# Order of the first tiles in an attention and FFN kernel: tile 0 first, transposes of tiles 1 to 4 inside the product one tile ahead

### What is the reference?

```python
xn = layernorm(x)                                  # x: 2048 tokens x 1024, over the last axis
# attention: 32 heads of 32, causal, ALiBi slopes
qkv = clip(einsum("bsd,ed->bse", xn, Wqkv), -8, 8)
q, k = layernorm(q) * q_w + q_b, layernorm(k) * k_w + k_b
probs = softmax(causal(q @ k.T * 32 ** -0.5 + alibi))
attn = einsum("bsd,ed->bse", probs @ v, Wout)
# feed-forward with a binarized weight
W = mean(abs(weight_real), axis=1) * sign(weight_real)
out = x + attn + einsum("bsi,oi->bso", xn, W) + bias
```

### What does the change do?

The load of tile 2 is issued after the fourth block of the FFN weight instead of after the sixth. GpSimd prepares tile 2 between the magnitude and the sum of block 1, ahead of its wait for all signs. ScalarE finishes tile 0 alone, makes signs 0 to 2, copies tile 0's transposes out and only then normalizes tile 1; tile 1's copy follows the last sign. VectorE takes tile 0 to the end ahead of tile 1's low part. On TensorE the transposes of tile 1 lie inside product 0, behind its fourth step, and those of tiles 2, 3 and 4 inside products 1, 2 and 3, behind the fifth step; before, tile 2's lay behind the seventh step of product 1, tile 3's behind the sixth of product 2, and tile 4's between products 2 and 3. The steady loop begins with tile 4 and is followed by tile 14.

```diff
--- before.py
+++ after.py
@@ -415,7 +415,7 @@
             load_x(1, 1, 0)
             for j in range(KT):
                 sp.dma_start(wf[:, j, :], wffn_t[j * P:(j + 1) * P, :]).then_inc(wf_ld[j], 16)
-                if j == KT - 3:
+                if j == KT // 2 - 1:
                     load_x(2, 0, 1)
             load_x(3, 1, 1)
             for t in range(2):
@@ -592,10 +592,12 @@
             pool.sem_inc(abs_done, 1)
             pool.wait_ge(sign_done, 2)
             magnitude(1)
+            f_step(2, 0)
             sum_up(1)
             pool.wait_ge(sign_done, KT)
             for i in range(1, NT // 2 - 1):
-                f_step(i * 2, 0)
+                if i > 1:
+                    f_step(i * 2, 0)
                 magnitude(i + 1)
                 f_step(i * 2 + 1, 1)
                 sum_up(i + 1)
@@ -721,15 +723,14 @@
 
             act.wait_ge(ones_set, 1)
             nc.scalar.activation(table, ones[:, 0:1], ACT.Sign)
-            for t in range(2):
-                normalize_x(t, t, 0)
+            normalize_x(0, 0, 0)
             for j in range(KT):
                 act.wait_ge(wf_ld[j], 16)
                 nc.scalar.activation(wsl[F][:, j, 0, :], wf[:, j, :], ACT.Sign).then_inc(sign_done, 1)
-                if j == 1:
+                if j == 2:
                     xt_high(0, 0)
-                if j == 4:
-                    xt_high(1, 1)
+                    normalize_x(1, 1, 0)
+            xt_high(1, 1)
             normalize_x(2, 0, 1)
             for t in range(2):
                 split_hi(Q, t, t, 0)
@@ -909,17 +910,17 @@
             for t in range(2):
                 dve.wait_ge(x_ld[t], 16)
                 statistics(t, t, lambda: None)
-            for t in range(2):
-                x_low(t, t)
+            x_low(0, 0)
             xt_low(0, 0)
-            xt_low(1, 1)
             dve.wait_ge(x_ld[0], 32)
             statistics(2, 0, lambda: None)
+            x_low(1, 1)
+            xt_low(1, 1)
             dve.wait_ge(x_ld[1], 32)
             statistics(3, 1, lambda: None)
+            x_low(2, 0)
             for t in range(2):
                 split_lo(Q, t, t, 0)
-            x_low(2, 0)
             f_out(0, 0, 0)
             xt_low(2, 0)
             with dve.Fori(1, NT // 2 - 1) as j:
@@ -1113,16 +1114,23 @@
                 pe.wait_ge(xtl_out, ready(t))
                 block_product(F, t, p, between)
 
-            for t in range(2):
-                turn_x(t, t)
+            def signs_or_turn(k):
+
+                if k == 3:
+                    turn_x(1, 1)
+                pe.wait_ge(sign_done, k + 2)
+
+            turn_x(0, 0)
             pe.wait_ge(sign_done, 1)
-            f_product(0, 0, lambda k: pe.wait_ge(sign_done, k + 2))
-            f_product(1, 1, lambda k: turn_x(2, 0) if k == KT - 2 else None)
-            f_product(2, 0, lambda k: turn_x(3, 1) if k == KT - 3 else None)
-            with pe.Fori(1, NT // 2 - 1) as j:
-                for t, p in ((j * 2 + 1, 1), (j * 2 + 2, 0)):
+            f_product(0, 0, signs_or_turn)
+            for t in range(1, 4):
+                f_product(t, t % 2, lambda k: turn_x(t + 1, (t + 1) % 2) if k == 4 else None)
+            with pe.Fori(2, NT // 2 - 1) as j:
+                for t, p in ((j * 2, 0), (j * 2 + 1, 1)):
                     turn_x(t + 1, 1 - p)
                     f_product(t, p)
+            turn_x(NT - 1, 1)
+            f_product(NT - 2, 0)
             pe.wait_ge(ones_set, 1)
             pe.wait_ge(asum_done, KT)
             for c in range(2):
```

### What does the profiler show before the change?

One profiled execution on the slowest core, in us unless ns is written; L12 is line 12 of the kernel. 1 busy time (PEld: TensorE's weight loads), 2 busy tenths in 40 slices (PEclk: granted clock), 3 DMA queues, 4 the chain that ended last, 5 costly groups with the idle time before them and its releaser, 6 DMA issues.

```text
span 1312.7 us, 35664 instructions
## 1 busy us (share of the span) xinstructions
PE 1286.6 (98%) x14628; PEld 634.2 (48%) x14628; DVE 806.7 (61%) x1811; ACT 509.6 (39%) x1018; POOL 574.4 (44%) x360
## 2 busy tenths in 40 slices
PE   5999999999999999999999999999999999999998
PEld 3455444444444444444355555555555555444443
DVE  4665378788777772114688888888888887011111
ACT  6544011111111110000067777778777777600000
POOL 5553000000000000000047777777777777797664
PEclk9999999999999999999999999999999999999999
DMA  6555122222222227922123334444433331344443
GB/s 241 173 173 204 66 58 80 76 74 74 76 77 78 78 81 161 219 72 72 41 55 88 88 91 90 99 98 97 103 91 86 87 91 37 115 153 145 144 147 126
DMA packets 167718, 137.97 MB, mean 105 GB/s; under 512 B 116273, under 2 KB 132785, under 8 KB 167346
## 3 DMA queue, kind: packets, MB, share of 16 engines
q1 hardware_dynamic: 68020, 99.55, 25.1%
q10 hardware_dynamic: 99566, 36.50, 12.3%
HBM read 93.42 MB, written 42.21 MB: 103 GB/s over the span
## 4 chain that ended last, share of the span: by engine, by line
PE 96%; DVE 1%; DMA 1%; ACT 1%; POOL 1%; issue 0%; SPq 0%; DVEq 0%; ACTq 0%; POOLq 0%
PE ps L1085 59%; PE ps L1155 10%; PE ps L1210 10%; PE ps L1233 9%; PE ps L1239 3%; PE ps L1213 2%; PE ps L1074 1%; PE ps L1243 1%; PE ps L1252 1%; DMA arena<-in_x 0%; POOL arena L651 0%; DMA arena<-arena 0%; ACT arena L793 0%; PE ps L1162 0%; DVE ps L988 0%
## 5 line engine op out<-in xcount | busy, mean ns | idle before, releaser
L1085 PE MATMUL ps<-arena 128*128 128x512 f16 x3584 | 784.2, 380 | 0.3 <-ACT arena L708 0.3
L1085 PEld LDWEIGHTS ps<-arena 128*128 128x128 f16 (+1 forms) x3584 | 348.4, 98 | 423.4 <-issue 12.3
L793 ACT ACTIVATE arena<-ps 128x512 f32<-128x512 f32 (+3 forms) x768 | 332.5, 499 | 121.2 <-PE ps L1213 68.6
L988 DVE CUSTOM_DVE_ANT_0 ps<-ps,arena 128x128 f32<-128x128 f32 (+3 forms) x512 | 238.7, 519 | 37.6 <-PE ps L1155 37.2
L1210 PE MATMUL ps<-arena 128*32 128x512 f16 (+3 forms) x3072 | 254.4, 327 | 3.4 <-DVE arena L940 1.4
L1155 PE MATMUL ps<-arena 127*32 127x512 f16 (+3 forms) x3072 | 235.4, 328 | 0.2
L641 POOL TENSOR_TENSOR arena<-arena 128x2048 f32<-128x2048 f32 (+1 forms) x48 | 202.6, 4220 | 37.4 <-ACT arena L793 35.0
L651 POOL TENSOR_TENSOR arena<-arena 128x1536 f32<-128x1536 f32 (+1 forms) x32 | 93.8, 2932 | 254.8 <-PE ps L1233 182.9
L992 DVE TENSOR_REDUCE arena<-ps 128x1 f16<-128x512 f32 x256 | 166.8, 689 | 47.4 <-PE ps L1155 47.4
L564 POOL TENSOR_TENSOR small<-small 128x1 f32<-128x1 f32 x48 | 19.5, 406 | 382.8 <-DVE small L876 381.1
L1233 PE MATMUL ps<-arena 128*32 128x512 f32 (+3 forms) x1536 | 159.6, 486 | 0.5 <-issue 0.3
(11 more groups left out here) (55 smaller groups left out, 843.6 us busy)
## 6 DMA issues: line engine op xcount, KB each, us to landing
arena<-in_x SPq DMA_DIRECT2D x32, 512.0 KB, 5.2
arena<-in_wqkv_t SPq DMA_DIRECT2D x48, 256.0 KB, 6.1
base_scr<-arena SPq DMA_DIRECT2D x16, 512.0 KB, 3.0
v_scr<-arena SPq DMA_DIRECT2D x16, 512.0 KB, 2.9
arena<-r_scr SPq DMA_DIRECT2D x32, 256.0 KB
arena<-base_scr SPq DMA_DIRECT2D x16, 512.0 KB, 4.2
out_dram<-arena SPq DMA_DIRECT2D x16, 512.0 KB, 6.1
arena<-v_scr ACTq DMA_DIRECT2D x14, 512.0 KB, 4.2
```

Source lines behind the costliest of these rows:

```text
L793: nc.scalar.activation(slot(c)[:, j, :], ps[:, TRB[x % RB], 0:w], ACT.Exp, scale=SCALE).then_inc(exp_done, 1)
L988: ins = nc.vector.tensor_tensor_reduce(tile, tile, mnat[:, HALF - width:HALF], scale=-1.0, scalar=3e38, op0=ALU.add, op1=ALU.min, accum_ou ...
L1085: ins = nc.tensor.matmul(dst[c], lhs(k, a), wparts[:, k, b, c * HALF:(c + 1) * HALF], start=(k == 0 and (a, b) == order[0]), stop=(k == KT ...
```

### How fast was the old version?

| what | value |
|---|---|
| median of 3 runs | 1314.6 us (1312.99 to 1315.31) |
| the profiled execution | 1314.75 us, its span 1312.7 us |
| TensorE matmuls busy | 1286.6 us, 98% of the span |
| VectorE, GpSimd, ScalarE busy | 806.7, 574.4, 509.6 us |
| chain that ended last | PE 96%; DVE, DMA, ACT and POOL 1% each |
| TensorE waiting for L893 (`x_low`), first 150 us | 16.3 us in 3 waits, longest 11.4 us |
| TensorE waiting for L708 (`xt_high`), first 150 us | 0.3 us, once |
| two Sign activations of ScalarE from 14.05 us | 1.99 us |

### What did the forecast say?

TensorE bounds the first 55 us except at two places, and its end sets the time. 1.7 + 0.9 + 0.5 = 3.1 us, or 4.9 with the clock kept; 4.1 taken, giving 1310.5 us, range 1308.5 to 1313.3.

### Did it help?

New time over old: 0.9977, so close to no change.

The changed kernel takes 1310.96 us in the median (14 runs, 1310.23 to 1312.71), the kernel before 1314.57 us in as many runs beside it (1310.73 to 1317.09). The ratio is 0.9977, 95% interval 0.9968 to 0.9986: 3.6 us faster. The profiled execution has a span of 1309.4 us (before: 1312.7). The times of the kernel before spread over 6.4 us, those of the changed one over 2.5 us; the experiments come back to this.

A forecast was written before the change was run, and what follows sets the result against it.

The forecast's parts named there:

- The start of product 0: TensorE's first product: starts near 14.2 instead of 17.14 us, ends at 24.1 instead of 25.8; 1.7 us saved, 1.1 if clock rises late.
- The wait moves and shrinks: The 2.69 us wait for tile 4's low part becomes about 1.8 us ahead of tile 5's transposes; saves 0.9 us.
- small waits around product 2: TensorE's short waits around product 2 in the first stage: another 0.5 us saved.
- The clock: kept: Behind the wait for tile 4: 1.8 us more saved if the shorter gap leaves the clock up.
- The sum to the end: Whole kernel: 3.1 us, or 4.9 with the clock kept, nearly all reaching the end; 4.1 taken.
- the two places: Where TensorE is not the bound in the first 55 us: product 0's start (1.7 us) and tile 4's wait (0.9 us).
- The way it could have ended slower: Weight blocks behind tile 2's load stop product 0 at its signs; two 4.5 us gaps, 1318 us; chance of slower 0.04.

### Why was the prediction right, and where its numbers differ?

**The main cause.** The change saves time in the first 55 us of TensorE's work, and the largest part of the saving is idle time taken out of it. TensorE's idle time between its first transposes and product 4 falls from 5.16 to 3.04 us: it waits 1.16 instead of 2.22 us ahead of product 0, a wait of 0.25 us ahead of product 2 is gone, and the wait behind tile 3 or 4 is 1.88 instead of 2.69 us. The comparison that leaves the fall of the clock out is with the kernel before with 12 idle-filling matmuls in its 2.69 us wait: nothing is ready earlier there and no run shows a fall of the clock (8 of 11 have a mean clock of 1.000). Against it, on the same chip, the changed kernel starts product 4 2.49 us earlier, ends 2.5 us earlier, and is 2.65 us faster in the median (1310.94 against 1313.59 us; the ratios to the kernel before, 0.9970 to 0.9988 and 0.9990 to 1.0008, do not overlap). Part of that lead, some 0.8 us by the spacing of matmuls, is the first rise of the clock, at 19.3 instead of 20.9 us; the other 1.7 us are the idle time. Whether the change brings the rise earlier is not shown.

The second, smaller part is the fall to 1.2 GHz behind the last wait, which part of the executions of the kernel before have and none of the changed kernel's shows. In one execution it is worth 1.63 us. In the medians it is not seen clear of noise: the kernel with the wait filled is 0.6 us faster than the kernel before, but the interval of their ratio, 0.9990 to 1.0008, holds 1. The medians of the changed kernel and the kernel before differ by 3.6 us (ratio 0.9977) in one comparison and 3.3 us (0.9979) in the other.

**The start of product 0: right, by a term left unsaid.** The prediction put it at 14.2 us and the product's end at 24.1 instead of 25.8, saving 1.7 us. It started at 14.49, and the lead in the middle of product 1 was 1.63 us. But idle time removed while the clock is low is worth only half: the same matmuls take 0.43 us there and 0.22 behind the rise. So the 1.06 us less of waiting are worth about 0.5 us, and some 1.2 us come from the first rise of the clock, at 18.5 us instead of 20.9. The prediction named 20.93 us as the rise; with that, its own figures (16 matmuls from 14.2 us, tile 1's transposes, 16 matmuls) end at 25.3 us and save 0.5. Its 24.1 needs a rise near 18.4 us, which it did not state or argue. That it came at 18.5 is in part luck, as it differs by execution: 18.5 us in one profile of the changed kernel, 19.3 in another, where the first 16 matmuls of product 0 took 5.58 and 6.02 us. The Trainium skill, "TensorE: Matmul & The Clock Gate" (Part 1, "What's actually happening"), says that the same kernel shows different numbers of slow matmuls from run to run. These two profiles agree.

**The wait moves and shrinks: right.** The prediction took 4.4 us of VectorE and ScalarE work from one set of transposes to the next, set 12 matmuls (2.6 us) against it where 8 had stood, and expected 1.8 us of wait ahead of tile 5's transposes. It is 1.88 us, there. The further 0.5 us that it gave to small waits around product 2 came out as 0.4, though the profile of before shows one wait of 0.25 us there. With tile 4's transposes put back between products 2 and 3 the wait was 1.81 us ahead of tile 4 and product 4 started at 50.30 instead of 50.59 us: that tile's move is worth nothing. With the start changed and the transposes of tiles 2 to 4 left where they were the wait was 2.70 us; the four matmuls more behind tile 3's transposes, 0.86 us, account for the difference. With tile 4's transposes one step later, and so 8 matmuls behind them again, the wait was 2.74 us.

**The clock: kept, with a wrong picture behind it.** The prediction read the fall as a fixed cost of the kernel before, sized it at 1.8 us (the two rows behind the wait give 0.81 + 0.82 = 1.63, and 1.63 is what the fall cost), and took about half of it. The changed kernel kept the clock: none of its 25 runs has a mean clock of 0.998, and 20 have 1.000. But the fall is no fixed cost of a 2.7 us wait. In 50 runs of kernels with that wait (before, and the start changed alone) 17 have the mean of 0.998 that points to a fall; two profiled executions with waits of 2.70 and 2.74 us kept 2.4 GHz. The profile of before that the prediction used was one of those with a fall. That profile also has the latest first rise, 20.9 us, where the two that kept the clock have 17.2 and 18.9; whether the two things hang together is not shown.

**What spreads the times is open.** The times of the kernel before spread over 6.4 us and those of the changed one over 2.5. The fall does not explain it: with the wait filled and no fall, the times still lie in two groups and within 3.0 us, where the kernel before beside it has 3.3. On that chip the runs of the kernel before without a fall had a median span of 1310.2 us and those with one 1312.7, more apart than the 1.63 us that a fall costs.

**The sum to the end: size off.** The prediction had 4.9 us with the clock kept, and said that nearly all should reach the end. The profile shows 4.51 us at product 4 (1.63 by the middle of product 1, 0.81 in the wait, 1.66 in the transposes and product behind it, 0.4 around product 2), and 3.31 us at the end. Its argument was that TensorE has no idle time in the rest of the stage, which is true of the stage: the lead is 4.51 us to the end of stage V. It did not look further; the loss in attention is a term that it put at nothing. There TensorE waits for the transfers of single rows for 1.3 us where it waited 0.6, which is 0.7 of the 1.2 us lost. (In the second profile of the changed kernel these waits are 1.2 us, and the lead over that same execution of before goes from 4.15 to 3.73 us.) All seven other profiles lose on that execution of before behind stage V, from 0.2 to 3.1 us, so the loss may say as much about that execution as about the change. What makes these transfers later, or whether they are later in most runs, stays open. That the predicted 4.1 us lie near the measured 3.6 is in part luck: halving a fall that the profile of before had whole took 0.8 us off the sum, about what attention took back unforeseen.

**Two parts that need each other.** The prediction added the two places, the start and the wait for tile 4, as if they were independent. They are not: with the transposes of tiles 2 to 4 moved and the start left as it was, tile 2's low part came 1.09 us too late for its new place and TensorE's idle time was 5.19 us, none of it saved; that kernel's ratio to before was 0.9993 (0.9981 to 1.0004). With the start changed and the transposes left, idle time fell only to 4.11 us, the wait of 2.70 us and its chance of a fall stayed, and the ratio was 1.0008 (0.9997 to 1.0018). Its interval lies wholly above the whole change's (0.9970 to 0.9988), so the start alone does not give the gain; why it gives none at all is open. The interval of the moved transposes alone touches the whole change's, so there it is the idle time that shows the need for both, not the time.

**The way it could have ended slower** was that the weight blocks issued behind tile 2's load would stop product 0 at its signs, for 1318 us. (Two gaps of 4.5 us added to its own sums, 1309.7 and 1311.5 us, would give 1318.7 and 1320.5.) They did not: ScalarE made the last five signs without a pause from 16.52 to 21.35 us, and the last matmul of product 0 ended near 24.4.

### What carries over to other kernels?

When transposes of the next tile stand inside a product, count the matmuls behind them against the time that the other engines need from one set of transposes to the next; the difference is the wait at the place where the pattern changes to "transposes first", and it moves with that place instead of vanishing. Idle time removed while the clock is still low is worth half of its length, so a sum at the start of a kernel must say when it takes the clock to rise. A stretch at the low clock in one profile need not be in every execution: look at the mean granted clock of each run before its price goes into a sum, and take the stretch away by itself to see what it is worth in the median. And a lead won in the first stage should be followed to the end of the trace, as a later stage with short waits on transfers can take part of it back.

### What did the runs show of the hardware?

- Behind about 2.7 us of idle time of TensorE the granted clock fell to 0.50 in some executions (3.4 us of it in the profile of before, costing 1.63 us) and stayed at 1.00 in others, with the same work before and behind the wait (2.69 against 2.70 us). Behind 1.88 us no fall is seen: none of 35 runs has a mean of 0.998 (25 have 1.000; 0.999, in ten, decides nothing), and the three profiles kept 1.00.
- The first rise of the clock came between 17.2 and 20.9 us in profiles whose first transposes began within 0.3 us of each other (11.2 to 11.5 us). A matmul of 512 columns took 0.43 us ahead of the rise and 0.22 behind it.
- In the kernel with the wait filled, product 4 started 1.66 us earlier than in the profile of before, and the end of the span came only 1.2 us earlier: a difference won at the start did not arrive whole there either.
